# Attention with a context, one kernel: key squares on ScalarE, two low halves on GpSimd, tokens rounded earlier

## The chip, the cores and the metric

The kernel runs on one core of a Trainium2 chip. The metric is the device time of one execution in microseconds; lower is better. TensorE is PE, VectorE is DVE, ScalarE is ACT, GpSimd is POOL and SyncE is SP.

## What is computed

One layer of a gated vision-language block, in float32: 8 rows of 256 tokens of width 256, each row with a context of 1601 tokens. Each of 8 key groups has 2 query heads of width 128 for the tokens' own keys and 2 for the context's keys. Then comes a mixture of 8 experts, one per token, with a shared expert beside it. Cut to what matters:

```python
ln_out = _ln(hidden_states, ln_w, ln_b)
q  = _ln(_fp8_linear(ln_out, wq))     # and k, qx; v without _ln
kvx = einsum('bsi,oi->bso', cond, w_kv_x)
kx, vx = split(kvx); kx = _ln(kx)     # over 128 columns of a head
core = _gqa(q, k, v); xout = _gqa(qx, kx, vx)
cat = fp8(concatenate([core, xout]) / proj_smooth)
x = x + tanh(g_xattn) * einsum('bsi,oi->bso', cat, wproj) * scales
x = x + tanh(g_ffn) * (shared(ln(x)) + routed(ln(x)))
```

## The kernel before

Each engine has its own program; semaphores alone order them. A float32 operand of a matmul is split into two 16-bit halves, a high one (`..._hi`, rounded by ACT) and a low one (`..._lo`, the difference, made by DVE or POOL), and three matmuls take the place of one.

**Passes.** The attention part is 64 passes: 8 rows of the batch, in each 8 groups g0 to g7. A pass attends for one group (15 tiles of keys, k = 0 to 14: two of the tokens, thirteen of the context) and beside that prepares the next group or two. A step k of a pass is, on PE: scores of tile k+2 (`scores`), the jobs of the step, and the product of tile k with the values (`pv`, L650 to L652). ACT makes two exponentials of the score of tile k+1 (`p_f` and its half `p_hi`, L756 and L757) and then its share of the jobs. The low half `p_lo` of tile k+1 is made at step k by DVE (`low`, L979) where k+1 is even and by POOL (L1136) where it is odd; `pv` waits for it.

**Jobs.** `STEP_JOBS` is an order written out by hand: which jobs stand in which step. PE fills one of two PSUM work slots, in turn; ACT and DVE empty it; the last of them frees it, and PE's next job but one waits for that. KV0 to KV6 project two tiles of context keys and values (ACT copies the keys to `raw_k`, L703, and the values to `v_hi`, L704; DVE makes `v_lo`, L884, and frees the slot). SP0 and SP1 project the tokens; ST and KT turn the queries and the keys; MS and MX find each query's largest score, NS and NC bring these to the row that holds them; OT turns the group's output, PJ0 and PJ1 multiply it by `wproj` (g0 only), XA0 and XA1 turn the next row's tokens (g6 only).

**Statistics.** DVE takes BN_STATS of every key tile (L887) and of the tokens' slices (L878). Two chains of small dependent DVE instructions make mean and 1/deviation from them (`norms`, `moments` L178 to L184, `rsqrt` L162 to L166): the early one, over the tokens' 10 columns and the first 6 key tiles, is spread over steps 8 to 11 by `SELF_CHAIN` with `bend` (L950) in between; the late one, over 7 key tiles, stands whole at step 3. The columns of the key weights are centred when they are loaded, so a key's mean is zero. POOL scales the keys (`scale_keys`, L1114) and makes `key_terms`.

**Once a row.** In g1 DVE normalises the next row's tokens (`norm_tokens`). In g5 (`phase_a`, G - 3) DVE makes their magnitudes at steps 7 and 10 (`token_magnitudes`) and POOL rounds them in four instructions at steps 8 to 12 (`round_tokens`, the two of a half through the same `q_sum`). The next row's context is split in two parts: ACT rounds it (`ctx_hi`, L740) in g5 at step 9 and in g6 at step 4, DVE takes the low half (`split_ctx`, L1013) in g5 at step 13 and in g6 at step 6. Before its first instruction in g6 DVE waits until the tokens are rounded.

**Queues.** SP issues all transfers of the attention part, in the order of the passes. Its load of the context's second part stands at the head of g6 and waits for the first part's low half.

**Experts.** 39 steps: 12 of the shared expert, 23 blocks of 128 tokens, 4 of the shared expert. In a shared step PE makes gate and up, ACT and DVE the hidden values `h_f`, ACT their high half (L1612) and POOL the low one (L1804); PE's down product (L1513) waits for it. From step 6 on POOL also scatters the tokens to their experts' slots, 16 indirect transfers (L1831); near the end it gathers the results, 16 more (L1837).

## Time and profile before

| | us |
|---|---|
| median of 3 runs | 3710.53 |
| lowest and highest run | 3710.39, 3721.86 |
| profiled execution | 3698.06 |
| its span, first to last instruction | 3696.3 |

| engine | busy, share of the span |
|---|---|
| PE | 2926.5 us, 79% |
| DVE | 3083.6 us, 83% |
| ACT | 2114.7 us, 57% |
| POOL | 1313.7 us, 36% |

The page comes from one execution, taken by the hardware profiler. Matmuls are pipelined and their ends are modelled, so a busy PE is not a PE at its peak. An idle time stands with the instruction that ended it and with what released that instruction.

### The profile page before, as it was taken

To read this page: it belongs to the slowest core of one execution; us is meant where nothing else is said; L and a number is where in the kernel's file an instruction comes from. 1 tells how busy PE (TensorE), PEld (TensorE's weight loads), DVE (VectorE), ACT (ScalarE), POOL (GpSimd) and SP (SyncE) were. 2 spreads that over 40 slices of the span, in tenths; PEclk is the share of its full clock that TensorE was granted. 3 is DMA by queue.
4 is the path that set the end of the run, shared out by engine and by line. 5 is a ranking of instruction groups with operands and counts; after the bars stand their busy time and mean duration, and the time that the engine had idled before them with its cause. 6 is when DMAs were issued, how large, how long until landed. Compare 5 with 4: busy or idle time off the path is not lost. (4 is left out here: it accounts for less than half of the span.)

```text
span 3696.3 us, 81865 instructions
## 1 busy us (share of the span) xinstructions
PE 2926.5 (79%) x27075; PEld 2121.2 (57%) x27075; DVE 3083.6 (83%) x8637; ACT 2114.7 (57%) x4696; POOL 1313.7 (36%) x1445
## 2 busy tenths in 40 slices
PE   0578878787878878787878878787878878888677
PEld 0356656565656656565656656565656656666454
DVE  6689888899979898889979888899979898988523
ACT  0356665566646665566646665566646666666222
POOL 2124343334423343334324433334324343334222
PEclk9899999999989999999989999999989999999898
DMA  5000000000000001000000000000000000000512
GB/s 195 29 9 17 17 26 27 17 17 26 20 24 17 17 26 33 10 17 26 20 24 17 17 26 27 16 17 26 20 24 17 17 26 23 17 12 19 185 58 78
DMA packets 83410, 115.56 MB, mean 31 GB/s; under 512 B 7328, under 2 KB 67616, under 8 KB 82208
## 3 DMA queue, kind: packets, MB, share of 16 engines
q1 hardware_dynamic: 81440, 105.86, 9.1%
q8 instruction: 238, 3.90, 0.4%
q0 software_dynamic: 1536, 4.20, 0.3%
q14 instruction: 196, 1.61, 0.1%
HBM read 83.54 MB, written 26.49 MB: 30 GB/s over the span
## 5 line engine op out<-in xcount | busy, mean ns | idle before, releaser
L1136 POOL TENSOR_TENSOR p_lo<-p_f,p_hi 128x512 f16<-128x512 f32 x448 | 530.2, 1184 | 1684.5 <-ACT p_hi L757 1683.8
L650 PE MATMUL o_ps<-v_hi,p_hi 128*128 128x129 f16 (+1 forms) x3840 | 720.3, 224 | 202.3 <-DVE p_lo L979 155.7
L652 PE MATMUL o_ps<-v_hi,p_lo 128*128 128x129 f16 (+1 forms) x3840 | 719.3, 224 | 0.0
L651 PE MATMUL o_ps<-v_lo,p_hi 128*128 128x128 f16 (+1 forms) x3840 | 717.8, 223 | 0.0
L703 ACT ACTIVATE raw_k<-work 128x256 f32<-128x256 f32 (+1 forms) x448 | 165.0, 368 | 871.8 <-PE work L560 871.3
L756 ACT ACTIVATE p_f<-score 128x512 f32<-128x512 f32 (+1 forms) x960 | 570.8, 595 | 27.8 <-PE score L631 16.5
L757 ACT ACTIVATE p_hi<-score 128x512 f16<-128x512 f32 (+1 forms) x960 | 577.5, 602 | 0.0
L560 PE MATMUL work<-wkv_hi,ctx_hi 128*128 128x256 f16 (+1 forms) x1664 | 480.2, 289 | 122.0 <-DVE selfT_lo L897 71.8
L650 PEld LDWEIGHTS o_ps<-v_hi,p_hi 128*128 128x128 f16 (+1 forms) x3840 | 382.1, 100 | 265.4 <-DVE p_lo L979 166.5
L910 DVE TENSOR_REDUCE mx<-work 128x1 f32<-128x834 f32 x512 | 508.4, 1013 | 6.6 <-DVE xt L831 3.4
L979 DVE TENSOR_TENSOR p_lo<-p_f,p_hi 128x512 f16<-128x512 f32 (+1 forms) x512 | 466.8, 912 | 24.3 <-ACT p_hi L757 13.5
L560 PE MATMUL work<-wkv_lo,ctx_hi 128*128 128x256 f16 (+1 forms) x1664 | 476.6, 286 | 0.0
L560 PE MATMUL work<-wkv_hi,ctx_lo 128*128 128x256 f16 (+1 forms) x1664 | 475.2, 286 | 0.0
L651 PEld LDWEIGHTS o_ps<-v_lo,p_hi 128*128 128x128 f16 (+1 forms) x3840 | 382.4, 100 | 24.9 <-issue 0.3
L652 PEld LDWEIGHTS o_ps<-v_hi,p_lo 128*128 128x128 f16 (+1 forms) x3840 | 382.8, 100 | 0.0
L629 PE MATMUL score<-selfT_hi,kxT_hi 128*128 128x512 f16 (+1 forms) x832 | 327.1, 393 | 26.9 <-issue 16.4
L631 PE MATMUL score<-selfT_hi,kxT_lo 128*128 128x512 f16 (+1 forms) x832 | 327.5, 394 | 0.0
L630 PE MATMUL score<-selfT_lo,kxT_hi 128*128 128x512 f16 (+1 forms) x832 | 327.2, 393 | 0.0
L580 PE MATMUL work<-kxT_hi,selfT_hi 128*128 128x417 f16 x1024 | 267.9, 344 | 74.9 <-DVE v_lo L884 70.5
L560 PEld LDWEIGHTS work<-wkv_hi,ctx_hi 128*128 128x128 f16 (+1 forms) x1664 | 173.3, 104 | 241.8 <-DVE selfT_lo L897 100.5
L884 DVE TENSOR_TENSOR v_lo<-work,v_hi 128x256 f16<-128x256 f32 (+1 forms) x448 | 179.5, 401 | 154.3 <-ACT v_hi L704 144.4
L1114 POOL TENSOR_TENSOR raw_k<-raw_k,rstd 128x762 f32<-128x762 f32 (+1 forms) x128 | 201.0, 1571 | 199.9 <-DVE rstd L166 199.9
(256 smaller groups left out, 6644.2 us busy)
## 6 DMA issues: line engine op xcount, KB each, us to landing
smooth<-inv_smooth SPq DMA_DIRECT2D x64, 256.0 KB, 3.4
piece<-in_w_experts SPq DMA_DIRECT2D x64, 216.0 KB, 3.1
w_split<-piece_hi SPq DMA_DIRECT2D x64, 108.0 KB, 2.7
w_split<-piece_lo SPq DMA_DIRECT2D x64, 108.0 KB, 3.1
ctx_in<-in_ctxT SPq DMA_DIRECT2D x8, 833.0 KB, 4.5
w_stage<-in_w_self SPq DMA_DIRECT2D x8, 768.0 KB, 6.8
ctx_in<-in_ctxT SPq DMA_DIRECT2D x8, 768.0 KB, 4.5
ew_hi<-w_split SPq DMA_DIRECT2D x1, 6048.0 KB, 24.9
```

The source lines that it names most:

```text
L560: last = nc.tensor.matmul(o, (ctx_hi, ctx_hi, ctx_lo)[part][:, c, t * P:t * P + r], (wkv_hi, wkv_lo, wkv_hi)[part][:, c, bass.ds(wg * 2 * ...
L629: nc.tensor.matmul(o, k_hi, q_hi, start=True, stop=False)
L630: nc.tensor.matmul(o, k_hi, q_lo, start=False, stop=False)
L631: nc.tensor.matmul(o, k_lo, q_hi, start=False, stop=True).then_inc(scores_done, 1)
L650: nc.tensor.matmul(o, ph, v_hi[0:r, ap, k, :], start=first and j in (0, 3), stop=False, skip_group_check=True)
L651: nc.tensor.matmul(o[:, 0:D], ph, v_lo[0:r, ap, k, :], start=False, stop=False, skip_group_check=True)
L652: last = nc.tensor.matmul(o, pl, v_hi[0:r, ap, k, :], start=False, stop=final, skip_group_check=True)
L756: nc.scalar.activation(p_f[0:r, k % RING, :], s, ACT.Exp, scale=SCALE)
L757: nc.scalar.activation(p_hi[0:r, k % RING, :], s, ACT.Exp, scale=SCALE).then_inc(exp_done, 1)
L910: nc.vector.tensor_reduce(mx[:, j % 2, 4 + j // 2:5 + j // 2], spans, AX_XY, ALU.max).then_inc(free, 1)
L979: nc.vector.tensor_tensor(p_lo[0:r, k % RING, :], p_f[0:r, k % RING, :], p_hi[0:r, k % RING, :], ALU.subtract)\
L1136: nc.gpsimd.tensor_tensor(p_lo[0:r, m % RING, :], p_f[0:r, m % RING, :], p_hi[0:r, m % RING, :], ALU.subtract).then_inc(plo_pool, 1)
```

## The change

- The 13 BN_STATS of the key tiles go. ACT makes the square of each key tile, straight from the work slot and between its copies of keys and values, with the sum over the 128 columns as a second output (`k_square`). One DVE instruction per chain (`key_variance`) makes the variance from it. The early chain's moments cover the tokens' 10 columns alone; the late chain has no moments any more.
- `p_lo` of tile 10 goes from DVE to POOL.
- The low half of the next row's context goes from DVE to POOL, at step 10 of g5 and step 7 of g6.
- The magnitudes and the rounding of the next row's tokens go from g5 to g3 (`TOKEN_BODY`), and DVE's wait for them from g6 to g4.
- `STEP_JOBS`, `SELF_CHAIN`, `SCALE_STEPS` and the steps of the experts' weight pieces and of the late key scaling get new values.
- In the experts' part, the low half of a shared step from step 6 on goes from POOL to DVE (`shared_lo`).

```diff
+STEP_JOBS = {0: ["KT0", "ST0"], 1: [], 2: ["ST1", "KV6"], 3: ["MS0", "MS1"], 4: ["KV0", "MX0"], 5: ["SP0"],
+             6: ["KT1", "SP1"], 7: ["MX1", "KV1"], 8: ["MX3", "KV2"], 9: ["MX4", "OT"], 10: ["NS"],
+             11: ["MX5", "KV3"], 12: ["KV4", "MX6"], 13: ["MX2", "MX7"], 14: ["KV5", "NC"]}
+TOKEN_BODY = 3
-            proj, prep, phase_a = ..., not last and g == G - 3
+            proj, prep, phase_a = ..., not last and g == TOKEN_BODY
 def moments(...):
-    yield from rsqrt(nc, rstd, tmp[3], tmp[2], wait)
+    if rstd is not None:
+        yield from rsqrt(nc, rstd, tmp[3], tmp[2], wait)
-        stats = sb("stats", [P, 10 + CT, 6], F32)
+        stats = sb("stats", [P, 10, 6], F32)
+        square = sb("square", [P, CT, D], BF16)
+        k_square = sb("k_square", [P, CT], F32)
-        PIECE_HI_STEP, PIECE_LO_STEP = 5, 6
-        CTX_STEPS = {G - 3: (0, 9, 13), G - 2: (1, 4, 6)}
-        SCALE_STEPS = {12: (0, 4), 13: (4, 9), 14: (9, 10)}
+        PIECE_HI_STEP, PIECE_LO_STEP = 3, 4
+        CTX_STEPS = {G - 3: (0, 9, 10), G - 2: (1, 4, 7)}
+        SCALE_STEPS = {12: (0, 1), 13: (1, 8), 14: (8, 10)}
+        POOL_TILES = (1, 3, 5, 7, 9, 10, 11, 13)
+        DVE_TILES = tuple(k for k in range(NT) if k not in POOL_TILES)
 # ACT, job KV
                     nc.scalar.activation(raw_k[0:r, t0:t0 + n, :], o[:, :, 0:D], ACT.Copy)
+                    for t in range(t0, t0 + n):
+                        nc.scalar.activation(square[0:r, t, :], o[:, t - t0, 0:D], ACT.Square,
+                                             accum_out=k_square[0:r, t:t + 1])
 # DVE
-        SELF_CHAIN = {8: 7, 9: 5, 10: 2, 11: 99}
+        SELF_CHAIN = {8: 4, 9: 4, 10: 5, 11: 99}
-                    for t in range(t0, t0 + n):
-                        last = nc.vector.bn_stats(stats[0:r, 10 + t, :], raw_k[0:r, t, :])
+            def key_variance(self, half):
+                return nc.vector.tensor_scalar(st_d[:, lo:hi], k_square[:, lo - 10:hi - 10], 1.0 / D, EPS, ALU.mult, ALU.add)
 # norms
+                if half == 0:
+                    yield from moments(nc, stats[:], D, mean[:, 0:10], None, ...)
+                yield wait(self.key_variance(half))
+                for _ in rsqrt(nc, rstd[:, lo:hi], st_d[:, lo:hi], st_c[:, lo:hi], wait):
                     if after_mean:
                         next(after_mean, None)
                     yield
-                        if proj and g == G - 2:
+                        if self.more and g == TOKEN_BODY + 1:
                             self.dve.wait_ge(rq_done, (b + 1) * ST + ST)
-                    if attend and k % 2 == 1:
+                    if attend and k + 1 in DVE_TILES:
                         self.low(k + 1)
-                    if attend and proj and g in CTX_STEPS and k == CTX_STEPS[g][2] and (phase_a or g == G - 2):
-                        self.split_ctx(CTX_STEPS[g][0])
 # POOL
-        LATE_NORM_STEP, KEY_STEP = 5, 13
+        LATE_NORM_STEP, KEY_STEP = 4, 13
+            def split_ctx(self, part):
+                self.pool.wait_ge(ctx_hi_done, (self.b + 1) * len(CTX_PARTS) + (part + 1))
+                nc.gpsimd.tensor_tensor(ctx_lo[:, :, c0:c1], ctx_in[:, :, 0:c1 - c0], ctx_hi[:, :, c0:c1], ALU.subtract)
+                    if attend and proj and g in CTX_STEPS and k == CTX_STEPS[g][2] and self.more:
+                        self.split_ctx(CTX_STEPS[g][0])
 # experts
+        SCATTER_STEP = 6
+                def shared_lo(s):
+                    dve.wait_ge(h_hi_done, s + 1)
+                    nc.vector.tensor_tensor(h_lo[:, s % 2, :], h_f[:, s % 2, :], h_hi[:, s % 2, :], ALU.subtract)
+                    if STEPS[s][0] == "shared" and s >= SCATTER_STEP:
+                        shared_lo(s)
 # POOL, experts
-                    if STEPS[s][0] == "shared":
+                    if s < SCATTER_STEP:
                         hidden_lo(s)
```

## Rows read from the trace of the kernel before

**Rows 1.** The page's first part: busy us (share of the span) xinstructions, by engine.

```profile
PE 2926.5 (79%) x27075; PEld 2121.2 (57%) x27075; DVE 3083.6 (83%) x8637; ACT 2114.7 (57%) x4696; POOL 1313.7 (36%) x1445
```

**Rows 2.** Windows, one row's passes: start:end us, busy by engine, clock, DMA.

```profile
1004.60:1063.30 58.70, 48.81 (x454) 36.52 (x453) 44.38 (x125) 31.13 (x70) 17.89 (x21) 0.94 0.14 43
1063.30:1126.40 63.10, 46.72 (x403) 33.72 (x402) 56.69 (x168) 33.66 (x78) 19.75 (x21) 0.89 0.04 11
1126.40:1171.60 45.20, 39.41 (x394) 29.27 (x394) 42.12 (x123) 28.98 (x64) 17.12 (x20) 1.00 0.06 17
1171.60:1219.10 47.50, 41.17 (x396) 30.11 (x395) 41.98 (x123) 31.12 (x71) 17.90 (x21) 0.96 0.06 16
...
1266.60:1319.70 53.10, 42.08 (x397) 30.34 (x395) 50.83 (x129) 32.84 (x73) 27.94 (x25) 0.94 0.07 20
1319.70:1372.00 52.30, 40.91 (x409) 29.85 (x410) 47.62 (x131) 35.10 (x79) 18.50 (x20) 1.00 0.08 26
1372.00:1417.90 45.90, 39.55 (x397) 29.37 (x396) 42.81 (x124) 31.17 (x71) 17.98 (x21) 1.00 0.06 17
```

**Rows 3.** PE's timeline, pass at 958.8: start, us, instruction, [idle before <-releaser].

```profile
961.88 0.30 PE L560 MATMUL work<-wkv_hi,ctx_hi 128*65 128x256 f16 x1 [1.45 <-DVE selfT_lo L897]
...
972.78 0.28 PE L547 MATMUL work<-w_self,xq_hi 128*128 128x260 f16 x1 [1.17 <-DVE v_lo L884]
...
989.69 0.23 PE L650 MATMUL o_ps<-v_hi,p_hi 128*128 128x129 f16 x1 [2.14 <-DVE p_lo L979]
```

**Rows 4.** DVE's groups by form, whole span: xcount, busy us, mean ns, idle.

```profile
L979 DVE TENSOR_TENSOR p_lo<-p_f,p_hi 128x512 f16<-128x512 f32 x448 | 423.4, 945 | 21.3 <-ACT p_hi L757 11.3
L887 DVE BATCH_NORM_STATS2 stats<-raw_k 128x6 f32<-128x128 f32 x768 | 182.3, 278 | 0.0
L884 DVE TENSOR_TENSOR v_lo<-work,v_hi 128x256 f16<-128x256 f32 x384 | 161.7, 421 | 150.6 <-ACT v_hi L704 140.8
L178 DVE TENSOR_TENSOR st_a<-stats 128x7 f32<-128x7 f32 x64 | 56.1, 876 | 0.0
L184 DVE TENSOR_TENSOR st_d<-st_d,eps_w 128x7 f32<-128x7 f32 x64 | 10.6, 166 | 2.2
```

**Rows 5.** ScalarE's groups by line and form, whole span.

```profile
L703 ACT ACTIVATE raw_k<-work 128x256 f32<-128x256 f32 x384 | 147.5, 384 | 782.8 <-PE work L560 782.3
L711 ACT ACTIVATE selfT_hi<-work 128x128 f16<-128x128 f32 x128 | 37.0, 289 | 0.0
L1605 ACT ACT_TABLE_LOAD x1 | 1.3, 1283 | 0.0
```

**Rows 6.** GpSimd's groups by form, and DVE's two for the context's low half.

```profile
L1136 POOL TENSOR_TENSOR p_lo<-p_f,p_hi 128x512 f16<-128x512 f32 x448 | 530.2, 1184 | 1684.5 <-ACT p_hi L757 1683.8
L1086 POOL TENSOR_TENSOR ro<-q_sum,q_mag 128x1024 bf16<-128x1024 f32 x64 | 136.3, 2130 | 0.1
L1013 DVE TENSOR_TENSOR ctx_lo<-ctx_in,ctx_hi 128x1666 f16<-128x1666 f32 x8 | 22.6, 2829 | 6.2 <-ACT ctx_hi L740 6.2
L1013 DVE TENSOR_TENSOR ctx_lo<-ctx_in,ctx_hi 128x1536 f16<-128x1536 f32 x8 | 14.0, 1754 | 0.0
```

**Rows 7.** Timelines of GpSimd and DVE, one moment of the pass at 958.8.

```profile
994.26 1.16 POOL L1136 TENSOR_TENSOR p_lo<-p_f,p_hi 128x512 f16<-128x512 f32 x1 [5.38 <-ACT p_hi L757]
...
994.42 1.02 DVE L963 SCALAR_TENSOR_TENSOR norm_bias<-bent,rstd 128x4 f32<-128x4 f32 x1
```

**Rows 8.** Timelines of PE, GpSimd and DVE in the experts' part.

```profile
3535.01 0.39 PE L1513 MATMUL acc<-ew_hi,e_h_hi 128*128 128x256 f16 x1 [16.84 <-POOL e_h_lo L1804]
...
3532.80 0.96 POOL L1831 DMA_INDIRECT x_slots<-e_xn,e_slot  x1 [0.30 <-issue]
...
3691.77 1.28 DVE L1704 SCALAR_TENSOR_TENSOR e_x<-acc,gate,e_x 128x1024 f32<-128x1024 f32 x1 [0.50 <-PE acc L1513]
```

**Rows 9.** Windows: seven rows of passes, then five passes of the last row.

```profile
229.40:3136.90 2907.50, 2394.66 (x22627) 1752.10 (x22625) 2571.51 (x7281) 1785.56 (x3991) 1085.17 (x1149) 0.95 0.07 21
3136.90:3370.10 233.20, 202.58 (x1972) 149.02 (x1970) 211.34 (x610) 155.61 (x351) 89.54 (x101) 0.98 0.06 16
```

More of the change, by code:

```diff
@@ L143, in rest @@
         for g in range(1, G):
-            proj, prep, phase_a = not (last and g >= G - 2), not (last and g == G - 1), not last and g == G - 3
+            proj, prep, phase_a = not (last and g >= G - 2), not (last and g == G - 1), not last and g == TOKEN_BODY
             engine.body(b, g, Jobs(half, n), prep=prep, proj=proj, phase_a=phase_a)
@@ L511, in index @@
                 self.row = b + 1 if g >= G - 2 else b
+                self.more = not (isinstance(b, int) and b == B - 1)
             def kv_home(self, j):
@@ L703, in job @@
                     nc.scalar.activation(raw_k[0:r, t0:t0 + n, :], o[:, :, 0:D], ACT.Copy)
+                    for t in range(t0, t0 + n):
+                        nc.scalar.activation(square[0:r, t, :], o[:, t - t0, 0:D], ACT.Square, accum_out=k_square[0:r, t:t + 1])
                     nc.scalar.activation(v_hi[0:r, vp, ST + t0:ST + t0 + n, 0:D], o[:, :, D:2 * D], ACT.Copy).then_inc(kv_evac, 1)
@@ L779, in body @@
                         self.scale_self(*SCALE_STEPS[k])
-                    if attend and proj and g in CTX_STEPS and k == CTX_STEPS[g][1] and (phase_a or g == G - 2):
+                    if attend and proj and g in CTX_STEPS and k == CTX_STEPS[g][1] and self.more:
                         self.split_ctx(CTX_STEPS[g][0])
@@ L878, in job @@
                         last = nc.vector.bn_stats(stats[:, j * 5 + i, :], raw_self[:, j, c:c + D])
+                    if j == ST - 1:
+                        last.then_inc(stat_step, 1)
                 elif kind == "KV":
@@ L926, in job @@
                 jobs.step()
+            def key_variance(self, half):
+                lo, hi = CHAIN_COLS[half]
+                lo = max(lo, 10)
+                return nc.vector.tensor_scalar(st_d[:, lo:hi], k_square[:, lo - 10:hi - 10], 1.0 / D, EPS, ALU.mult, ALU.add)
             def norms(self, row, half, after_mean=None):
                 lo, hi = CHAIN_COLS[half]
-                dve, base = self.dve, row * STAT_STEPS + half * (STAT_STEPS // 2)
-                n = [1]
+                dve, base = self.dve, row * STAT_STEPS + half * EARLY_STEPS
+                n = [1 - half]
                 def wait(ins):
@@ L937, in wait @@
                     dve.wait_ge(stat_step, base + n[0])
-                dve.wait_ge(stat_step, base + 1)
-                for _ in moments(nc, stats[:, lo:hi], D, mean[:, lo:hi], rstd[:, lo:hi],
-                                 [x[:, lo:hi] for x in (st_a, st_b, st_c, st_d)], eps_w[:, lo:hi], wait):
-                    if after_mean and n[0] >= 5:
+                if half == 0:
+                    dve.wait_ge(stat_step, base + 1)
+                    yield from moments(nc, stats[:], D, mean[:, 0:10], None, [x[:, 0:10] for x in (st_a, st_b, st_c, st_d)],
+                                       eps_w[:, 0:10], wait)
+                yield wait(self.key_variance(half))
+                for _ in rsqrt(nc, rstd[:, lo:hi], st_d[:, lo:hi], st_c[:, lo:hi], wait):
+                    if after_mean:
                         next(after_mean, None)
                     yield
-                assert n[0] * 2 == STAT_STEPS
+                assert n[0] == (EARLY_STEPS, LATE_STEPS)[half]
             def bend(self):
@@ L1108, in key_terms @@
                                         key_bias[:].unsqueeze(1).unsqueeze(3).to_broadcast([P] + over), ALU.add).then_inc(keyed_done, 1)
+            def split_ctx(self, part):
+                c0, c1 = CTX_PARTS[part]
+                self.pool.wait_ge(ctx_hi_done, (self.b + 1) * len(CTX_PARTS) + (part + 1))
+                nc.gpsimd.tensor_tensor(ctx_lo[:, :, c0:c1], ctx_in[:, :, 0:c1 - c0], ctx_hi[:, :, c0:c1], ALU.subtract)\
+                    .then_inc(ctx_split, 1)
             def scale_keys(self, half):
@@ L1131, in body @@
                 for k, names in enumerate(steps):
-                    if attend and k % 2 == 0 and k + 1 < NT:
+                    if attend and k + 1 in POOL_TILES:
                         m = k + 1
@@ L1386, in experts_block @@
         NORM_STEPS = 1 + MOMENT_STEPS + 1
+        SCATTER_STEP = 6
         shared_before = [sum(1 for kind, _, _ in STEPS[:s] if kind == "shared") for s in range(NS + 1)]
         def wait_split(engine, s):
-            if STEPS[s][0] == "shared":
+            if STEPS[s][0] == "shared" and s < SCATTER_STEP:
                 engine.wait_ge(h_split, shared_before[s] + 1)
+            elif STEPS[s][0] == "shared":
+                engine.wait_ge(h_split_late, shared_before[s] + 1 - SCATTER_STEP)
             else:
@@ L1824, in _ @@
                 for s in range(NS):
-                    if STEPS[s][0] == "shared":
+                    if s < SCATTER_STEP:
                         hidden_lo(s)
-                    if s == 6:
+                    if s == SCATTER_STEP:
                         pool.wait_ge(slot_done, 1)
```

22 lines of the change are left out of this document (10 added, 12 removed).

## Prediction, made before the change was run

> **What bounds the kernel now.** I read the page's busy shares first [rows 1]: DVE 83%, PE 79%, ACT 57%, POOL 36%. No engine is full on average, so the stages must be read apart. Cut at DVE's rounding of each group's outputs, the attention part is 64 passes, eight per row of the batch. Their windows [rows 2] show what a mean hides. A plain pass (g2, g7) takes 45.2 to 45.9 us: DVE is busy 42.1 to 42.8, PE 39.4 to 39.6, ACT 29.0 to 31.2, POOL 17.1 to 18.0. g3 and g4 (one row stands for both) hold the same work and take 47.5: DVE works as long, but PE's own work grows from 39.4 to 41.2 at a granted clock of 0.96 instead of 1.00, that is, one stretch at 1.2 instead of 2.4 GHz. g0, g1, g5 and g6 carry extra work and take 52 to 63 us; there DVE reaches 56.7 (g1), 50.8 (g5) and 47.6 (g6).
>
> PE's timeline of one plain pass [rows 3] then tells what PE waits for in its 6.3 us of idle time (45.9 less 39.55): 1.45 us for DVE's selfT_lo, 1.17 for DVE's v_lo, 2.14 for DVE's p_lo. In all three cases DVE sits deep in its own list. So DVE sets the pace, and PE's 39.5 is the floor right under it.
>
> **The change, part by part** (all per plain pass, against the profiled execution).
>
> Squares. The 13 BN_STATS of the keys leave DVE: 182.3 us for 768 full tiles [rows 4] is 0.24 us each, and 13 of them 3.1; they overlap their neighbours somewhat, so I take 2.6. In their place ACT gets 13 squares of 128x128 from PSUM with an accumulated sum. No row shows one. The nearest is a Copy of that shape from PSUM, 289 ns [rows 5]. The bare stream of 128 more columns is 0.1 us (384 less 289, [rows 5]): the lower bound, if a square's fixed part overlaps its neighbours. If reading the sum costs a second instruction like it, 0.58 is the upper. A gain is excluded, since nothing leaves ACT. I take 0.35, near the Copy row: 4.6 us of ACT, which goes from 31.1 to 35.7 of some 43. That is not hidden altogether. The squares stand between raw_k and v_hi, DVE's v_lo waits for v_hi, and v_lo frees the work slot that PE needs two jobs later. A pair's way through that slot after PE is now two ACT copies of 0.38 and a v_lo of 0.42 us [rows 4, 5]; it becomes 0.7 longer, six times a pass. Half of it I count as hidden by PE's scores and products in between: 6 x 0.35 = 2.1 us (bounds 0 and 4.2; with the dear square 6).
>
> One tile more on GpSimd. p_lo of tile 10 leaves DVE: 0.945 us [rows 4]. POOL pays 1.18 [rows 6] out of a pass in which it idles over 27.
>
> Shorter statistics. The late chain drops from seven instructions ahead of the root to one. The first of them costs 0.88 us, mostly blocked, and each of the other six 0.16 to 0.17 [rows 4]: 1.85 less 0.3 for the new one is 1.5. The early chain gains one instruction, 0.2. DVE's sum: 2.6 + 0.9 + 1.5 - 0.2 = 4.8; I take 4.6, DVE from 42.8 to 38.2.
>
> New steps for the jobs. KT0 stands beside ST0, no job at step 1, and KV jobs alternate with MX or none, so a job seldom follows at once on the one that holds its slot. The chain's seven-and-five lumps (steps 8 and 9) become 4, 4, 5, and the tile whose p_lo was late behind them is POOL's. With the shorter chain ahead of v_lo, the three named waits (4.76 us) should go. What is left is 1.6, plus the 2.1 of the squares: 39.5 + 3.7 = **43.2 us**, and PE or the work slot ends last, not DVE (38.2 plus the 3.1 it waits today, 41.3).
>
> Low half of the context on GpSimd. DVE loses 1.75 us in g5 (1536 elements) and 2.83 in g6 (1666) [rows 6]. POOL's price is worked out from 1.18 for 512 and 2.13 for 1024 elements [rows 6]: 3.1 and 3.3 us. It is put behind p_lo of tile 11 (g5, step 10) and before that of tile 9 (g6, step 7), and those wait behind it. POOL waits there for ACT's ctx_hi, one or three steps earlier in ACT's list. SyncE's load of the second part waits for the first part's low half, now three steps earlier, so nothing on that queue is late.
> For DVE it is not all gain, because POOL can block it for as long as it works (next paragraph). g5: 43.2 plus 2.4 for that blocking and for ACT's ctx_hi, which stands in g5 today too = 45.6 (bounds 43.2, all hidden, and 48).
>
> Here the trace says something against the change. A norm_bias of 4 elements on DVE took 1.02 us, and it ended with the POOL instruction that had begun just before it [rows 7]. The Trainium skill, SBUF — State Buffer, section "SBUF: two separate sides", says why: a DVE instruction with two SBUF inputs and a GpSimd one lock a shared port pair, and the loser waits for the whole instruction. By that rule every microsecond given to POOL may come back as DVE blocking; it makes the second rival.
>
> Tokens rounded in the fourth group. g5's DVE excess over a plain pass, 8.0 us [rows 2], less 1.75 is 6.3 for the magnitudes with their blocking. It moves to g3, which has about 1.9 us of DVE slack: 43.2 + 4.4 = 47.6. The wait for the rounded tokens moves from g6's to g4's first DVE instruction. Behind it stands all of DVE, but POOL ends these roundings at step 12 of g3, so it should cost nothing; without that cover one rounding, 2.1 us a row.
>
> Others: g1 is DVE's: 63.1 - 4.6 = 58.5. g6: 52.3 - 4.6 = 47.7, with its context half coming back as blocking. g0 has 9.4 us more PE work than a plain pass [rows 2] and 3.6 more idle, of which I keep half: 43.2 + 9.4 + 1.9 = 54.5.
>
> Experts. h_lo of the shared steps from 6 on goes to DVE, which idles there. PE waited 16.84 us for one that POOL could make only after its 16 scatters [rows 8]. The blocks behind need the scattered rows, whose last scatter starts at 3532.80, so not all is won: I take 8 (bounds 0 and 16.8). At the end POOL makes the last low halves behind its gathers, and DVE's last sum, at 3691.77, still waited for a product that needs one [rows 8]: I take 3 us (0 to 5).
>
> **How the numbers follow.** One row: before 58.7 + 63.1 + 45.2 + 47.5 + 47.5 + 53.1 + 52.3 + 45.9 = 413.3; after 54.5 + 58.5 + 43.2 + 47.6 + 43.2 + 45.6 + 47.7 + 43.2 = 383.5. That is 29.8 less; the 56 passes average 415.4 a row [rows 9], and half of the 2.1 difference goes too: 30.8 x 7 = 216. The last row's five plain passes, 233.2 [rows 9], become 216: 17. Two groups prepared ahead of the first pass and the last prepared one: 8. Experts: 11. Together 252. The profiled execution took 3698.1 (its span of 3696.3 and 1.8 around it): 3446. The median of the runs lies 12.4 above the profiled one, 3710.5, and so **3458**.
> Bounds: squares hidden altogether, -2.1 in 54 passes (seven a row, g1 being DVE's, and the last five), 3345; all on the path, +2.1 in each, 3571.
>
> **Rivals.**
> (1) Squares hidden and the stalls gone: plain passes of 41.1, **3345**. For it: ACT idles over 14 us a pass. Against: ACT's idle time lies ahead of raw_k, where it waits for PE. Chance 0.08.
> (2) The lock: POOL gains 1.2 us a pass and 6.4 a row, 15.8 us a row, and all of it blocks DVE on the path: 7 x 15.8 = 110 more, **3570**. For it: [rows 7], and the first statistics instruction takes 0.88 us where its like takes 0.17 [rows 4]. Against: freed DVE has slack to be blocked in. Chance 0.10.
> (3) The work slot takes the place of DVE: a square costs 0.5, 6 us of it on the path, a plain pass is 39.5 + 1.6 + 6 = 47.1 as before, and only g1, g5 and the experts gain: **3640**. For it: DVE waits for v_hi already. Against: most pairs find DVE late today. Chance 0.13.
> (4) Slower, by one mechanism: Square doesn't lie in the table that serves Copy, Identity and Exp, and each of the 7 KV jobs of a pass pays two table loads of 1.283 us [rows 5]: 18 us, ACT 31.1 + 4.6 + 18 = 53.7 us, over the pass of today. 54 passes at +6.5: about **4050**. It decides from 1.13 us per square on, where ACT alone fills 45.9 (31.1 + 13 x 1.13). For it: Square does not occur in the trace. Against: Copy, Identity and Exp alternate in every pass without a load, and only the line of Silu shows a further one. Chance 0.07.
> The Trainium skill, ScalarE: Activation LUTs, section "Table sets", has cheap functions in every set as filler without naming Square there; no run here shows it.
> (5) No change: rivals 2 and 3 together, + 110 and + 180, 3748, or **3700** if half the lock is hidden. Chance 0.04.
> My forecast has the rest, 0.58. About 0.3% (11 us) is what a measurement can tell from no change. Faster: 0.58 + 0.08 + 0.10 + 0.13 = 0.89; same 0.04; slower 0.07. The range from 3340 to 3640 takes in the forecast's bounds (3345 and 3571), rivals 1 and 2, and half of rival 3: 0.58 + 0.08 + 0.10 + 0.07 = 0.83; rivals 4 and 5 and the other half of rival 3 are left out.
>
> **What would show it.** Right: plain passes of 42 to 44 us at clock 1.00; DVE near 38 in them; no BN_STATS of raw_k; the 2.14 us wait gone. PE's remaining waits should name v_lo of KV jobs. Squares near 0.35 us and ACT near 36. DVE instructions stretched to 3 us in g5 and g6 would be rival 2. More than two table loads would be rival 4. Wrong above all: if plain passes stay over 45 us though DVE fell by 4, the pace was the slot's, not DVE's.

## The result, and the profile after

The changed kernel takes 3617.34 us (median of 3 runs, 3615.01 to 3618.55) against 3710.53: a ratio of 0.974, 95% interval 0.971 to 0.977. The forecast was 3458: the sign was right and the time lies in the range, but of 252 us forecast only 93 came. The profiled execution has a span of 3613.3 against 3696.3 us, 83.0 less. The page's first part, as in [rows 1]:

```profile
PE 2890.4 (80%) x27075; PEld 2091.8 (58%) x27075; DVE 2811.3 (78%) x7418; ACT 2306.5 (64%) x6360; POOL 1424.2 (39%) x1513
```

DVE's busy time fell by 272 us and the span by less than a third of that. One row's passes, g0 to g7 from top to bottom, as in [rows 2] (window, its length, busy PE, PEld, DVE, ACT, POOL, granted clock, DMA):

```profile
1394.20:1448.90 54.70, 46.65 (x459) 35.37 (x457) 38.56 (x106) 34.58 (x97) 20.11 (x22) 1.00 0.15 47
1448.90:1506.40 57.50, 43.61 (x403) 30.99 (x401) 52.78 (x149) 35.55 (x100) 19.62 (x22) 0.94 0.04 11
1506.40:1551.40 45.00, 39.05 (x389) 28.76 (x390) 36.74 (x105) 32.68 (x94) 18.28 (x20) 1.00 0.06 17
1551.40:1601.70 50.30, 42.21 (x396) 30.50 (x394) 45.09 (x109) 34.04 (x97) 28.62 (x25) 0.93 0.05 15
1601.70:1647.60 45.90, 39.84 (x396) 29.26 (x395) 37.69 (x103) 34.10 (x97) 19.46 (x21) 1.00 0.06 17
1647.60:1698.70 51.10, 42.10 (x397) 30.91 (x396) 41.38 (x105) 35.54 (x98) 22.56 (x22) 0.93 0.10 32
1698.70:1753.10 54.40, 42.87 (x413) 31.07 (x411) 42.45 (x112) 38.52 (x106) 22.35 (x22) 0.97 0.05 14
1753.10:1799.00 45.90, 39.84 (x397) 29.27 (x395) 37.69 (x104) 34.10 (x97) 19.46 (x21) 1.00 0.05 17
```

The plain pass (g4, g7) is the line to read. DVE is busy 37.7 us in it, 5.1 less than before, as forecast; PE is at its floor of 39.8; the length is 45.9, the very length that g7 had before. (g4 fell from 47.5 to the same 45.9: its stretch of half clock is gone, 1.00 against 0.96.) What DVE lost in busy time it gained in idle time. PE's timeline of the g7 pass at 1348.3 shows what PE waits for in place of the three waits of [rows 3]:

```profile
1354.79 0.23 PE L655 MATMUL o_ps<-v_hi,p_hi 128*128 128x129 f16 x1 [1.44 <-DVE yo L1007]
1361.38 0.28 PE L552 MATMUL work<-w_self,xq_hi 128*128 128x260 f16 x1 [0.33 <-DVE v_lo L894]
1377.17 0.38 PE L596 MATMUL work<-identb,mx_neg 128*1 128x128 bf16 x4 [0.99 <-DVE mx L916]
1383.65 0.28 PE L565 MATMUL work<-wkv_hi,ctx_hi 128*128 128x256 f16 x1 [1.67 <-DVE mx L916]
1387.80 0.53 PE L585 MATMUL work<-kxT_hi,selfT_hi 128*128 128x417 f16 x2 [0.40 <-DVE mx L916]
1392.94 0.39 PE L634 MATMUL score<-selfT_hi,kxT_hi 128*128 128x512 f16 x1 [0.88 <-ACT selfT_lo L725]
```

The waits for DVE's selfT_lo (1.45) and p_lo (2.14) are gone and the one for v_lo fell from 1.17 to 0.33. Others stand in their place, above all 0.99, 1.67 and 0.40 us for a maximum (mx) of an MX job that frees a work slot; the last row waits for a selfT_lo too, but for ACT's part of it. The rows sum to 5.7 us, and 3.4 of that (v_lo and the three mx) are waits for a work slot.

Where the 83.0 us came from, as in [rows 9]: seven rows of passes, then the last row's five plain passes, then the experts' part (from the 64th rounding of outputs to the end):

```profile
225.30:3070.20 2844.90, 2364.11 (x22628) 1728.25 (x22627) 2328.80 (x6203) 1953.70 (x5447) 1194.51 (x1218) 0.97 0.07 21
3070.20:3297.70 227.50, 199.58 (x1972) 146.33 (x1971) 189.00 (x515) 170.14 (x481) 97.25 (x105) 1.00 0.06 17
...
3359.10:3613.30 254.20, 192.56 (x1291) 123.68 (x1291) 105.76 (x249) 68.39 (x133) 47.83 (x101) 0.88 0.36 114
```

and the same experts' part before:

```profile
3430.60:3696.30 265.70, 192.69 (x1291) 124.17 (x1291) 100.01 (x239) 68.39 (x133) 58.05 (x111) 0.87 0.34 110
```

The rows gave 62.6 (forecast 216), the last row 5.7 (17), the experts 11.5 (11); the rest, 3.2, lies at both ends of the attention part. The miss is in the rows.

### The profile page after: what moved, and what is told of

Its sections match the earlier page's. It is cut to its first block and busy times, and to the rows that moved or that the text cites. A ratio compares the mean times of both kernels' runs of the same rounds, so it can differ in the third digit from the quotient of the medians.

```text
span 3613.3 us, 82216 instructions
## 1 busy us (share of the span) xinstructions
PE 2890.4 (80%) x27075; PEld 2091.8 (58%) x27075; DVE 2811.3 (78%) x7418; ACT 2306.5 (64%) x6360; POOL 1424.2 (39%) x1513
## 5 line engine op out<-in xcount | busy, mean ns | idle before, releaser
L1155 POOL TENSOR_TENSOR p_lo<-p_f,p_hi 128x512 f16<-128x512 f32 x512 | 618.3, 1208 | 1520.6 <-ACT p_hi L764 1520.4
L763 ACT ACTIVATE p_f<-score 128x512 f32<-128x512 f32 (+1 forms) x960 | 579.0, 603 | 48.1 <-PE score L636 44.0
L764 ACT ACTIVATE p_hi<-score 128x512 f16<-128x512 f32 (+1 forms) x960 | 584.9, 609 | 0.0
L565 PE MATMUL work<-wkv_hi,ctx_hi 128*128 128x256 f16 (+1 forms) x1664 | 472.5, 284 | 130.2 <-DVE mx L916 108.1
L916 DVE TENSOR_REDUCE mx<-work 128x1 f32<-128x834 f32 x512 | 516.4, 1019 | 13.6 <-PE work L585 3.1
L565 PE MATMUL work<-wkv_lo,ctx_hi 128*128 128x256 f16 (+1 forms) x1664 | 469.3, 282 | 0.0
L994 DVE TENSOR_TENSOR p_lo<-p_f,p_hi 128x512 f16<-128x512 f32 (+1 forms) x448 | 363.0, 810 | 55.2 <-ACT p_hi L764 51.2
L585 PE MATMUL work<-kxT_hi,selfT_hi 128*128 128x417 f16 x1024 | 275.7, 353 | 74.9 <-DVE mx L916 45.6
```

What stands on the lines that cost most here:

```text
L565: last = nc.tensor.matmul(o, (ctx_hi, ctx_hi, ctx_lo)[part][:, c, t * P:t * P + r], (wkv_hi, wkv_lo, wkv_hi)[part][:, c, bass.ds(wg * 2 * ...
L763: nc.scalar.activation(p_f[0:r, k % RING, :], s, ACT.Exp, scale=SCALE)
L764: nc.scalar.activation(p_hi[0:r, k % RING, :], s, ACT.Exp, scale=SCALE).then_inc(exp_done, 1)
L916: nc.vector.tensor_reduce(mx[:, j % 2, 4 + j // 2:5 + j // 2], spans, AX_XY, ALU.max).then_inc(free, 1)
L994: nc.vector.tensor_tensor(p_lo[0:r, k % RING, :], p_f[0:r, k % RING, :], p_hi[0:r, k % RING, :], ALU.subtract)\
L1155: nc.gpsimd.tensor_tensor(p_lo[0:r, m % RING, :], p_f[0:r, m % RING, :], p_hi[0:r, m % RING, :], ALU.subtract).then_inc(plo_pool, 1)
```

## Experiments

Each run stands as a ratio to runs of the kernel before on the same chip, with its 95% interval; differences in us are of profiled spans (3613.3 for the changed kernel) unless the text says otherwise. "The pass" is the plain g7 pass, 45.9 us in the changed kernel.

**1. Was DVE's busy time the pace before?** The kernel before without 11 of the 13 BN_STATS (the buffer of the statistics starts at one in place of zero, so that the norms still find a number there):

```
-                    for t in range(t0, t0 + n):
-                        last = nc.vector.bn_stats(stats[0:r, 10 + t, :], raw_k[0:r, t, :])
+                    if j in (2, len(KV_TILES) - 1):
+                        last = nc.vector.bn_stats(stats[0:r, 10 + t0, :], raw_k[0:r, t0, :])
```

> The kernel before, with 11 of the 13 BN_STATS of the keys left out (the key norms then use constants in their place; the two that signal remain). DVE loses 11 x 0.24 = 2.6 us a pass, nothing else changes. Theory of the forecast, DVE's busy time sets the pace: 2.2 to 2.6 us in each of 61 passes, 3710 - 150 = 3560 (3545 to 3580). Theory of the slots: only the BN_STATS that stand ahead of an instruction that frees a slot or gives PE its tile are paid, about 0.3 of them as in the changed kernel (48 us for 3.1 us a pass): 3710 - 40 = 3670 (3650 to 3690).

Measured: 3668.7 us, ratio 0.987 (0.984 to 0.989), 50 us less than the kernel before took on the same chip, in the range of the theory of the slots (3650 to 3690). g7 and g2 of one row, and PE's longest wait in that g7:

```profile
1359.90:1407.20 47.30, 40.98 (x396) 30.09 (x395) 40.66 (x112) 31.10 (x70) 18.10 (x21) 0.96 0.05 17
1526.80:1571.40 44.60, 38.90 (x390) 28.95 (x391) 39.77 (x112) 29.46 (x66) 16.73 (x20) 1.00 0.06 17
...
1391.08 0.23 PE L650 MATMUL o_ps<-v_hi,p_hi 128*128 128x129 f16 x1 [2.08 <-DVE p_lo L979]
```

g2 lost 0.6 us, and g7 was even longer than the 45.9 of [rows 2], at a granted clock of 0.96. DVE is busy 2.2 us less in that g7, yet PE's idle time is 6.3 us (47.30 less 40.98) as before, and the wait for p_lo is still 2.08 us (2.14 before). So some 2.6 us less work (11 times 0.24; 2.2 and 2.4 in the two windows) is worth 0.8 us a pass (50 us over 61), near a third: DVE's sum did not set the pace. The forecast's first step falls here.

**2. The squares: later, left out, or BN_STATS again.** In the first kernel the squares read raw_k from SBUF behind the next step's exponentials, so that v_hi no longer stands behind them; in the second they are left out; in the third the 13 BN_STATS are back on DVE behind v_lo in their place:

```
-                        nc.scalar.activation(square[0:r, t, :], o[:, t - t0, 0:D], ACT.Square, accum_out=k_square[0:r, t:t + 1])
...
+                    self.squares.append((j, self.kv_home(j)[0] * len(KV_TILES) + (j + 1)))
...
+                    self.act.wait_ge(kv_evac, made)
+                    for t in range(t0, t0 + n):
+                        last = nc.scalar.activation(square[0:r, t, :], raw_k[0:r, t, :], ACT.Square, accum_out=k_square[0:r, t:t + 1])
+                    last.then_inc(squared, 1)
```

```
-                        nc.scalar.activation(square[0:r, t, :], o[:, t - t0, 0:D], ACT.Square, accum_out=k_square[0:r, t:t + 1])
...
+                    for t in range(t0, t0 + n):
+                        nc.vector.bn_stats(key_stats[0:r, t, :], raw_k[0:r, t, :])
```

> The changed kernel, but the squares of a pair of key tiles read raw_k in SBUF and stand behind v_hi and behind the next step's two exponentials, so that v_hi starts some 0.50 us earlier after raw_k (0.78 us in the changed kernel, 0.28 before). ACT's work stays. Theory of the slots (a pass waits for what DVE has queued ahead of the instruction that frees a work slot; of PE's 5.9 us of waits in a plain pass only the 0.34 us for v_lo and the 0.22 for p_hi hang on the squares): a plain pass 45.9 to 45.3 us, the kernel 3617 to about 3580 (bounds 3565 and 3615). Rival, the squares in the slot ate the forecast gain (6 pairs x 0.50 us = 3.0 us a pass, 61 passes): plain passes near 43, the kernel near 3435.

> The changed kernel without the squares of the keys (left out: the key norms use a constant in place of the sums of squares). ACT loses some 4.0 us a pass. Theory of the slots: as with the squares moved behind v_hi, about 3580 (bounds 3560 and 3615), because ACT has 10 us to spare in a pass. Rival, the squares in the slot: 3435. Rival, ACT's time itself counts (exponentials delayed): clearly faster than with the squares moved, by more than 20 us.

> The changed kernel without the squares, and with the 13 BN_STATS of the keys back on DVE behind v_lo (left out: their result is not used, the key norms use a constant). Against the kernel without squares (3534 us, plain passes 44.0) this adds only DVE work, 13 x 0.24 = 3.1 us a pass. Theory that DVE's busy time sets the pace, as forecast: 2.6 to 3.1 us a pass, 61 passes: 3690 to 3720. Theory of the slots (DVE has some 8 us of idle time in a pass, and only what stands ahead of an instruction that frees a slot PE waits for is paid): 0.5 to 1.5 us a pass, 3565 to 3625.

Measured: squares late 0.954 (0.952 to 0.955), span 3544.2; none 0.949 (0.948 to 0.951), span 3528.2; BN_STATS 0.964 (0.962 to 0.966), span 3580.4. The first two, 3551 and 3534 us, lie below the bounds that the theory of the slots gave them (3565 and 3560), the third, 3583, within its own. The g7 pass of each, in this order:

```profile
1321.20:1365.80 44.60, 39.51 (x397) 29.54 (x395) 36.91 (x105) 34.44 (x97) 19.64 (x21) 1.00 0.06 18
```

```profile
1311.40:1355.40 44.00, 39.31 (x396) 29.50 (x395) 37.20 (x104) 30.80 (x71) 19.45 (x21) 1.00 0.06 18
```

```profile
1334.80:1379.70 44.90, 39.49 (x396) 29.54 (x395) 40.26 (x117) 31.00 (x72) 19.25 (x21) 1.00 0.06 18
```

Three readings. The squares cost 1.9 us a pass (45.9 less 44.0), and 1.3 of it is their place, since ACT's work is the same in the first line (34.4 us). That lies between the two theories' 0.6 and 3.0: without the squares the waits for a maximum shrink as well (0.99 to 0.69, 1.67 to 1.50, 0.40 to none). The reading, not tested by itself, is that they hang on the end of v_hi too, because v_lo stands among the maxima in DVE's list. Second, the last two lines differ by 3.1 us of DVE's work and by 0.9 us of length: 0.29 per microsecond, as in experiment 1. Third, the squares as the change has them are dearer than the BN_STATS that they replace: 3613.3 against 3580.4, 33 us lost by that part. (That run keeps the short late chain, which the squares make possible; BN_STATS whose result is used would need the longer one.) And with no squares at all PE's main waits still stand (second kernel, the same pass):

```profile
1317.84 0.23 PE L655 MATMUL o_ps<-v_hi,p_hi 128*128 128x129 f16 x1 [1.44 <-DVE yo L1005]
...
1339.49 0.38 PE L596 MATMUL work<-identb,mx_neg 128*1 128x128 bf16 x4 [0.69 <-DVE mx L914]
1345.81 0.28 PE L565 MATMUL work<-wkv_hi,ctx_hi 128*128 128x256 f16 x1 [1.50 <-DVE mx L914]
```

**3. The order of the jobs.** The changed kernel with the old order (first lines of its edit below), then the kernel before with the new order and nothing else. The order takes in the steps of the jobs, of the statistics chain, of the scalings and of the experts' weight pieces:

```
-STEP_JOBS = {0: ["KT0", "ST0"], 1: [], 2: ["ST1", "KV6"], 3: ["MS0", "MS1"], 4: ["KV0", "MX0"], 5: ["SP0"],
...
+STEP_JOBS = {0: ["ST0", "ST1"], 1: ["KV6"], 2: ["MS0", "KT0"], 3: ["MX0"], 4: ["KV0"], 5: ["MX4", "SP0"], 6: ["MS1", "KT1"],
...
-        SELF_CHAIN = {8: 4, 9: 4, 10: 5, 11: 99}
+        SELF_CHAIN = {8: 7, 9: 5, 10: 2, 11: 99}
...
```

> The changed kernel with the steps of the jobs, of the statistics chain and of the scalings as they were before; squares, GpSimd's tile 10, the context and the tokens stay as changed. Theory of the slots: the order decides where DVE's chain meets a slot, so with 5 us less of DVE work the old order should lose part of its 4.8 us of waits too; plain passes 45 to 47.5, the kernel 3600 to 3700. Rival, the new order is what brings the gain: 3680 or more, near the kernel before. Rival, the new order costs and the lighter DVE brings the gain: below 3600.

> The kernel before with the new steps of jobs, chain and scalings, and nothing else of the change. Theory that the new order is where the attention gain of 72 us comes from: 3640 to 3670. Rival, the order trades g0 and g1 (shorter by 1.9 and 3.2 us in the lighter kernel) for plain passes (longer by 1.25): 3700 to 3725. Rival, without the lighter DVE the chain stands longer ahead of the maxima and it is slower: 3730 or more.

Measured: 0.970 (0.968 to 0.971) for the first, hardly off the changed kernel's 0.974. By passes it is a trade: the old order makes g7 44.7 instead of 45.9 and g6 52.2 instead of 54.4, but g0 56.5 instead of 54.7 and g1 61 instead of 57.5. The second run was the surprise: **0.967 (0.965 to 0.969), span 3582.1. The new order alone gains more than the whole change.** Its g0, g3 and g7:

```profile
1370.70:1424.90 54.20, 45.26 (x450) 34.65 (x448) 41.52 (x124) 31.10 (x71) 18.26 (x21) 0.99 0.14 47
...
1530.30:1576.10 45.80, 39.50 (x397) 29.54 (x395) 40.34 (x123) 30.98 (x72) 18.08 (x20) 1.00 0.06 17
...
1325.20:1370.70 45.50, 39.44 (x396) 29.49 (x395) 40.57 (x122) 30.95 (x71) 18.08 (x20) 1.00 0.06 17
```

Against [rows 2] g0 is 4.5 us shorter, g3 1.7 (the stretch of half clock is gone: 1.00 instead of 0.96) and g7 only 0.4. PE's waits in that g7 already have the shape of those after the whole change:

```profile
1331.57 0.23 PE L650 MATMUL o_ps<-v_hi,p_hi 128*128 128x129 f16 x1 [1.44 <-DVE yo L992]
1339.00 0.28 PE L547 MATMUL work<-w_self,xq_hi 128*128 128x260 f16 x1 [1.17 <-DVE v_lo L884]
1354.56 0.38 PE L591 MATMUL work<-identb,mx_neg 128*1 128x128 bf16 x4 [1.19 <-DVE mx L910]
1360.66 0.28 PE L560 MATMUL work<-wkv_hi,ctx_hi 128*128 128x256 f16 x1 [1.29 <-DVE mx L910]
```

So it is the order that took the waits for p_lo and selfT_lo away and brought those for yo and mx. Of the rest of the change this pass shows chiefly a shorter wait for v_lo (1.17 here, 0.33 after).

PE's waits in that g7 sum to 6.0 us (45.50 less 39.44 is 6.1), hardly less than before, so the 114 us lie elsewhere. The first line of the page, as in [rows 1], and DVE's first group, as in [rows 4]:

```profile
PE 2847.2 (79%) x27075; PEld 2086.3 (58%) x27075; DVE 2962.3 (83%) x8637; ACT 2106.7 (59%) x4696; POOL 1305.8 (36%) x1445
...
L979 DVE TENSOR_TENSOR p_lo<-p_f,p_hi 128x512 f16<-128x512 f32 x448 | 371.8, 830 | 39.6 <-ACT p_hi L757 30.5
```

The same number of instructions keeps PE busy 79 us less, at a mean granted clock of 0.972 instead of 0.949, and DVE 121 us less: the same p_lo takes 830 ns where it took 945. So much of the gain is work of PE that is no longer done at half clock, and DVE's busy time before was in part time in which it was held up. At the price of experiment 1, where 99 us less of DVE's busy time made the span 33 us shorter, the 121 us would be worth some 40 of the 114 (an estimate); how much the clock and the shorter waits each gave was not separated.

**4. The old order with BN_STATS** (the edits of experiments 2 and 3 together):

> The changed kernel with the old order and with the BN_STATS back on DVE in place of the squares (left out: their result is not used, the key norms use a constant); left of the change are the shorter late chain, tile 10 and the context on GpSimd, the tokens and the experts. In the new order BN_STATS in place of the squares gave 3583 against 3617. Theory that squares in the slot cost more than BN_STATS behind it in any order: 3610 - 34 = 3576 (3560 to 3600). Rival, in the old order DVE's list ahead of PE's waits is the fuller and the squares pay: 3610 to 3660.

Measured: 0.977 (0.975 to 0.979), 3621.5 us, in the rival's range. In the old order the squares pay a little (0.970 with them), in the new one they cost (0.974 against 0.964). By passes (medians of seven rows) the difference lies in g1 and g3, which hold DVE's token work: 62.9 against 61.1 and 54.9 against 53.4; g7 is 44.7 in both. Why the new order doesn't show the same there was not settled.

**5. The low half of the context back on DVE:**

```
-        CTX_STEPS = {G - 3: (0, 9, 10), G - 2: (1, 4, 7)}
+        CTX_STEPS = {G - 3: (0, 9, 13), G - 2: (1, 4, 6)}
...
-                nc.gpsimd.tensor_tensor(ctx_lo[:, :, c0:c1], ctx_in[:, :, 0:c1 - c0], ctx_hi[:, :, c0:c1], ALU.subtract)\
+                nc.vector.tensor_tensor(ctx_lo[:, :, c0:c1], ctx_in[:, :, 0:c1 - c0], ctx_hi[:, :, c0:c1], ALU.subtract)\
```

> The changed kernel with the low half of the context back on DVE at its old steps (g5 step 13, g6 step 6). Theory of the lock (GpSimd's 3.16 and 3.35 us stop DVE on the path): g5 51.1 to about 47.5, g6 54.9 to about 52, 7 rows x 6 us = 42 us, the kernel near 3575. Rival, DVE's own 1.75 and 2.83 us cost as much as the lock: within 10 us of 3617. Rival, the move saved as forecast: 3640 or more.

Measured: 0.961 (0.959 to 0.962), span 3578.6, 34.7 less, as the theory of the lock had it (3579 us, near 3575). The timelines of GpSimd, DVE and PE in the changed kernel's g5 show one moment; [rows 7] was a small case of the same:

```profile
1678.85 3.16 POOL L1126 TENSOR_TENSOR ctx_lo<-ctx_in,ctx_hi 128x1536 f16<-128x1536 f32 x1
...
1678.96 3.07 DVE L167 SCALAR_TENSOR_TENSOR rstd<-st_c,rstd 128x16 f32<-128x16 f32 x1
...
1686.77 0.40 PE L565 MATMUL work<-wkv_hi,ctx_hi 128*128 128x256 f16 x1 [5.25 <-DVE mx L916]
```

A DVE instruction of 16 columns lasts 3.07 us, until GpSimd is done (so in all seven rows; most others of its line take 0.17); the chain behind it is late, the maximum behind that too, and PE waits 5.25 us for the slot. Before the wait is over the granted clock falls to 0.50 (1.2 GHz), so that the matmul after it takes 0.40 instead of 0.28 us:

```profile
1684.90:1691.70 6.80, 4.93 (x27) 3.56 (x28) 3.74 (x12) 2.15 (x9) 2.49 (x8) 0.50 0.17 66
1681.30:1684.90 3.60, 0.22 (x2) 0.00 (x0) 3.42 (x10) 1.08 (x3) 1.85 (x2) 1.00 0.40 114
```

PE is busy 0.22 of the 3.60 us ahead of the fall. With the context on DVE:

```profile
1632.70:1679.00 46.30, 40.46 (x401) 29.73 (x399) 39.31 (x105) 35.80 (x99) 19.46 (x22) 1.00 0.08 20
```

g5 is 46.3 instead of 51.1, although DVE now makes the 1.75 us itself. The edit also moves the part from step 10 to step 13, so it does not tell the engine from the place. g6 moved less (55.4 to 53.7 in the mean of seven rows), so most of its length is not this lock. The Trainium skill, SBUF — State Buffer, section "SBUF: two separate sides", has it that of a DVE instruction with two SBUF inputs and a GpSimd one, whichever starts first keeps the shared port pair for its whole instruction. The 3.07 us, which begin 0.11 us behind the 3.16 and end with them, agree.

**6. Smaller parts taken back or done alone.** The chain's steps behind NS, two instead of five; the tokens in g5 again; tile 10 back on DVE; tile 10 alone on GpSimd in the kernel before:

```
-        SELF_CHAIN = {8: 4, 9: 4, 10: 5, 11: 99}
+        SELF_CHAIN = {8: 4, 9: 4, 10: 2, 11: 99}
...
-TOKEN_BODY = 3
+TOKEN_BODY = G - 3
...
-        POOL_TILES = (1, 3, 5, 7, 9, 10, 11, 13)
+        POOL_TILES = (1, 3, 5, 7, 9, 11, 13)
```

> The changed kernel with one number changed: of the statistics chain DVE does two steps, not five, behind the job NS (step 10), so that the maximum of MX5, which frees the slot for KV4, stands three steps of 0.47 us earlier in DVE's list; the three steps follow behind KV3. DVE's work is the same. Theory of the slots: PE's wait of 1.67 us ahead of KV4 in a plain pass falls to about 0.3 and nothing else becomes late (v_lo of KV4 waits 1.6 us for ACT today): 45.9 to 44.6, 61 passes, the kernel near 3545 (3535 to 3570). Rival, the wait moves on to the next job (MX6 or KV5): 3600 to 3620. Rival, DVE's busy time sets the pace: no change.

Measured: 0.971 (0.968 to 0.973). The aimed-at wait of 1.67 us fell to 0.25, and the pass only to 45.5, for others came behind it (the last three rows sum to 1.52 where 0.40 stood):

```profile
1376.09 0.28 PE L565 MATMUL work<-wkv_hi,ctx_hi 128*128 128x256 f16 x1 [0.25 <-DVE mx L916]
...
1379.68 0.53 PE L585 MATMUL work<-kxT_hi,selfT_hi 128*128 128x417 f16 x2 [0.42 <-DVE v_lo L894]
1380.62 0.53 PE L585 MATMUL work<-kxT_hi,selfT_hi 128*128 128x417 f16 x2 [0.41 <-DVE mx L916]
1383.16 0.28 PE L565 MATMUL work<-wkv_hi,ctx_hi 128*128 128x256 f16 x1 [0.69 <-DVE mx L916]
```

The rival was right: a wait removed in a chain of jobs that hand slots to each other moves on to the next job.

> The changed kernel with the next row's tokens rounded in the sixth group again (g5), where GpSimd now makes the low half of the context too. Theory that the rounding costs a group 4.6 us (g3 50.5 against 45.9 in g4), wherever it stands: g3 to 45.9, g5 51.1 to 55.7, the kernel 3617 within 15. Rival, in g5 it stands beside GpSimd's context half and both stop DVE: g5 over 57, the kernel 3635 or more.

Measured: 0.970 (0.967 to 0.972). g3 fell to 45.9 as expected, g5 rose to 53.3 in some rows and 56 in others: the place of the tokens hardly matters.

> The changed kernel with p_lo of tile 10 back on DVE (0.83 us a pass there in place of 1.21 on GpSimd). Theory that DVE sets the pace: 0.8 us a pass dearer, 3617 + 50 = 3667. Theory of the slots: DVE's instruction stands ahead of the maximum that the job NS and the next MX wait for (0.98 us of PE's waits in a plain pass), so also dearer, 3630 to 3665. Rival, the lock: one GpSimd instruction less that stops DVE's chain there (a 0.2 us instruction of it took 1.0): 3590 to 3617.

> The kernel before with p_lo of tile 10 on GpSimd, and nothing else of the change. In the order of before, PE's largest wait in a plain pass was for that tile (2.13 us, <- DVE p_lo). Theory that parts of the change pay only in the order in which they meet a wait of PE: the wait goes, about half of it comes up elsewhere, 1 us in 61 passes: 3650 (3600 to 3680), though taking the tile back from the changed kernel cost nothing (3611). Rival, the tile brings nothing in either order: 3700 to 3725.

Measured: 0.971 (0.969 to 0.974) for the tile taken back, which overlaps the changed kernel's interval; 0.994 (0.993 to 0.996) for the tile alone, between its two theories. In the old order the 2.13 us wait for p_lo did go, and PE then waited 1.93 us in one g7 pass and 2.20 in others for a maximum a little later: the wait moved on again.

**7. Put together.** Squares late and context on DVE; then also the old order in g2 and g4 to g7, the new one in g0, g1 and g3; then two chain steps behind NS in those three, or in g0 alone (`FIRST_JOBS` and `FIRST_CHAIN` hold the old order):

```
+NEW_ORDER = (0, 1, 3)
...
-        for n in STEP_JOBS[k]:
+        for n in (STEP_JOBS if g in NEW_ORDER else FIRST_JOBS)[k]:
...
-                        for _ in range(SELF_CHAIN.get(k, 0)):
+                        for _ in range((SELF_CHAIN if g in NEW_ORDER else FIRST_CHAIN).get(k, 0)):
```

> The changed kernel with the squares behind v_hi and the exponentials (that alone gave 3551) and the low half of the context on DVE at its old steps (that alone gave 3579, 38 below the changed kernel). If the two costs are apart, one in every pass and the other in g5 and g6: 3551 - 38 = 3513 (3500 to 3530). Rival, the deferred squares already took what the lock cost in g5 (there 51.1 to 49.5): 3530 to 3545.

> As the last, and g2 and g4 to g7 take the order of before (jobs, chain, scalings), while g0, g1 and g3 keep the new one. The old order alone gave, pass by pass against the changed kernel: g2 -1.1, g4 -1.25, g5 -1.2, g6 -3, g7 -1.25, but g0 +1.85, g1 +3.2, g3 +2.9. If order and squares act on different waits: 7 rows x 7.8 us = 55 below the last, about 3455. Rival, both shorten the same wait (a job for its slot): 3500 to 3515. Rival, passes of different order disturb each other at the seams: above 3515.

> The version with squares late, the context on DVE and the order mixed by group (3456), with the same chain steps (two in place of five behind NS) in g0, g1 and g3, the groups that keep the new order. Theory of the slots: 1.3 us in each of g0 and g3 (g1 is full with DVE's work), 7 rows x 2.6 = 18: 3438 (3430 to 3450). Rival, these groups wait for other things (tokens, projection of the outputs): 3456 within 6.

> The mixed version (3456) with two chain steps behind NS in g0 alone. With them in g0, g1 and g3 the kernel took 3463: g0 gave 1.4 us back (53.4 to 52.0), g3 lost 0.8 and g6 some 1.3, beside stretches of half clock. If groups stand apart: 7 x 1.4 = 10 below 3456: 3446 (3440 to 3452). Rival, g6's loss came from g0's shift: 3455 to 3465.

Measured: 0.944 (0.942 to 0.946); 0.930 (0.928 to 0.932); 0.931 (0.929 to 0.933); 0.932 (0.930 to 0.933). The first two steps add up as read from the passes: the span falls by 69 and 35 for each alone and 110 for both, then by 46 more for the mixed order. The chain steps give nothing in the sum, against both expectations (3463 for 3438, 3453 for 3446): g0 went from 53.4 to 52.0 in both, and g6 from 49.8 to about 51. The mixed version, 3456.4 us, is 7.0% under the kernel before and, by 0.930 over 0.974, 4.5% under the changed one. Its g7 pass, and PE's waits in it:

```profile
1287.80:1330.80 43.00, 39.75 (x397) 29.19 (x395) 39.34 (x103) 34.41 (x98) 19.69 (x21) 1.00 0.07 18
```

```profile
1291.06 0.30 PE L571 MATMUL work<-wkv_hi,ctx_hi 128*65 128x256 f16 x1 [1.25 <-DVE selfT_lo L924]
...
1322.84 0.53 PE L591 MATMUL work<-kxT_hi,selfT_hi 128*128 128x417 f16 x2 [0.95 <-DVE v_lo L915]
```

## Why the prediction was right or wrong

- **"DVE sets the pace now": wrong, and this is the step that failed.** The three waits of [rows 3] all named DVE, and from that the forecast took DVE's sum to be the bound. But DVE was idle 3.1 us in that pass, and taking 2.6 us of work from it was worth 0.8 (experiment 1), 3.1 us in the changed kernel 0.9 (experiment 2). A wait that names an engine tells which instruction PE stands behind, not that the engine is full. What the runs show in its place: the order of the jobs, with DVE's instructions left as they were, is worth 114 us (experiment 3). The reading that fits is that PE's own 39.8 us and a chain of jobs over two work slots pace a plain pass: a job waits until ACT and DVE have emptied its slot, and what counts is what stands ahead of that one instruction in their lists. It is argued from the rows, where slots are 3.4 of PE's 5.9 us of waits, and from the runs that moved instructions; no run gave PE a third slot, which would test it directly.
- **"The three named waits (4.76 us) should go": they did, all but 0.33 us, and the sum was still wrong**, because it had no term for what is late next. The new order puts the maxima of MX4 and MX5 behind the chain's steps and ahead of the slots of NS and KV4. 41.1 us without squares was forecast (39.5 + 1.6); the run without squares gave 44.0. With the order alone on the kernel before the same waits stand (experiment 3), and a wait made 1.42 us shorter by hand made the pass 0.4 shorter (experiment 6).
- **The squares: right in size.** 2.1 us a pass on the path forecast, 1.9 measured. ACT's rows, to which [rows 5] had only neighbours:

```profile
L710 ACT ACTIVATE square<-work 128x128 bf16<-128x128 f32 x768 | 204.0, 277 | 0.0
L710 ACT ACTIVATION_READ_ACCUMULATOR square<-work 128x1 f32 x768 | 161.9, 211 | 0.0
```

  The sum is read by an instruction of its own, the dear case (whose bound on the path is 7.0 by the price of 0.58, 12 squares of it, not 6), but the four of a pair overlap to 0.62 us, and v_hi behind them begins 0.50 us later: 0.25 to 0.31 a square where 0.35 was taken. ACT rose to 34.1 us (35.7 forecast). The trace has two table loads of 1.283 us, as before, neither in an attention pass: rival 4 did not occur. Only the comparison was missing, that the BN_STATS which they replace were worth 0.9 a pass.
- **The context on GpSimd: the bound was too narrow.** g5's excess over the plain pass was forecast at 2.4 us (0 to 4.8) and is 5.2 (51.1 less 45.9); with the context on DVE it is 0.4. GpSimd's own time was met: 3.16 and 3.35 us (3.1 and 3.3 forecast). The forecast had the lock of [rows 7] and priced it as DVE's loss, not as a wait that a slot hands on to PE with a stretch of half clock behind it. Rival 2 was right for this part (35 us of its 110).
- **g0 and g1: near, but by luck.** 54.7 and 57.5 us against 54.5 and 58.5. The forecast for g0 is a plain pass of 43.2 and 11.3 more; it is one of 45.9 and 8.8 more. g1 was to fall with DVE's work, 4.6 us; but the new order alone makes it 58.6 (median of seven rows, 64.0 before), and 11 BN_STATS less only 62.8.
- **g3: the tokens right, the pass under them wrong.** They cost 4.4 us over the plain pass, the forecast's very number (4.6 in the median row), so that g3 is 50.3 and not 47.6.
- **g6: wrong and only half explained.** 47.7 forecast, 54.4 measured in the row shown and 55.4 in the mean of seven. In such means the context on DVE makes it 53.7, the old order 52.0, and in the mixed version the old order 50.1 instead of 51.8: so 1.7 to 3.3 us are the order's and 1.6 the context's; the rest stays open.
- **Experts: right.** 11 forecast, 11.5 measured. The wait of 16.84 us [rows 8] is gone, and the scattered rows are waited for instead:

```profile
3463.93 1.11 PE L1480 MATMUL turn<-e_ident,e_xb 128*128 128x128 f32 x4 [7.76 <-DMA e_xb<-x_slots]
```

  The split is near too. Up to the first sum for which PE waits 1.47 us in both kernels (at 3556.59 us before, 3477.52 after) 7.6 us are won (8 forecast), and 3.9 behind it (3).
- **The rivals.** Nearest comes rival 3, the work slot in DVE's place (3640, given 0.13): its time is 23 us off, but with other numbers, so that the nearness is in part luck. The plain pass is 45.9 and not 47.1; a square holds v_hi back by 0.25 us and not 0.5 (v_hi begins 0.78 us after raw_k where it was 0.28, for two squares), and the squares are 1.9 us of the pass and not 6. Over the 54 passes that the bounds count, 47.1 would have given 3669 and not 3640. The last line of the prediction, plain passes over 45 us though DVE fell by 4, is what the windows show.

By parts, if they add: the new order alone takes 114 us from the span, the experts 11.5. The other parts of the change together give back some 43 in the attention passes (114.2 less 71.5): squares in place of BN_STATS 33, the context 35, and by subtraction some 25 gained by the shorter late chain, tile 10 and the tokens together; that last figure was not run by itself, and experiment 4 shows that the price of the squares depends on the order.
